# Two steps of attention scores between the tiles of W2, and a new order around the last value product and the first block of W1

### What is the reference?

```python
xn = _layernorm(x)
# attention part, on h = layernorm(xn) * g + b
scores = where(allowed, q k^T / sqrt(8), -inf)     # 0 <= i - j < 128
attn_out = softmax(scores) @ v @ WO + bO
ssm_out = states @ Cw                              # s = A * s + h @ Bw
g = sigmoid(h @ Wg + bg)
x1 = xn + g * attn_out + (1 - g) * ssm_out
s = x1 + gelu(layernorm(x1) @ W1 + b1) @ W2 + b2
# experts, on nf = rmsnorm(bf16(xn)); top 2 of 8
act = g * sigmoid(1.702 g) * (lin + 1)             # of nf @ mlp1_weight
ffn = xc + sum_e w_e * (act_e @ mlp2_weight[e] + mlp2_bias[e])
x = x + s * silu(ffn)
```

### Which lines change?

On TensorE, `share(0)` and `up(1)` are issued behind the last value product instead of ahead of it, and `maxima_out` behind the turning of the attention output. `up(2)` is issued ahead of Wo's product, the turning of h2 ahead of the down product of expert 5, and `mlp_up(0)` ahead of the down product of expert 6. The first two steps of the next sequence's scores (`EARLY = 2`) are issued behind the second and the third tile of W2. The product of the states (`AT_STATES`) goes from step 0 to step 2, the turning of h0 (`AT_H0`) from step 2 to step 3, and the sum behind W2 (`AT_SUM`) from half-step 1 to half-step 3.

On ACT, the copy of the attention output comes ahead of the first expert's linear half, the eviction of h2T between the two halves of expert 7, and the four scalings to h0 behind the second exponential of a sequence, instead of behind the whole sequence before. What is computed is the same.

```diff
-AT_STATES, AT_H0, AT_Q, AT_K, AT_U, AT_V, AT_G, AT_C = 0, 2, 4, 6, 8, 10, 12, 14
+AT_STATES, AT_H0, AT_Q, AT_K, AT_U, AT_V, AT_G, AT_C = 2, 3, 4, 6, 8, 10, 12, 14
-AT_SUM = 1
+AT_SUM = 3
+EARLY = 2
+AT_SCALE = 1
...
                 pe.wait_ge(expert_sb.sem, 6)
+                for n in range(EARLY):
+                    scores(0, 0, n, 0)
+                    scores(0, 0, n, 1)
...
                 for n in range(NCH + 4):
-                    if n < NCH:
+                    if EARLY <= n < NCH:
                         scores(b, q, n, 0)
                         scores(b, q, n, 1)
...
-                        if n == NCH + 1:
+                        if n == NCH + 2:
                             pe.wait_ge(*done(exp_ok, b))
+                            if nxt:
+                                pe.wait_ge(*done(mx_ok, b + 1))
                             share(0)
-                            if nxt:
-                                maxima_out(b + 1)
                             up(1)
...
                     turn_out(b, NS - 1)
+                    if nxt:
+                        maxima_out(b + 1)
...
                     turn4(bank(7), lambda t: ao[:, t]).then_inc(aoT_ps.sem, 1)
+                    up(2)
...
                     for e in range(2, E):
-                        up(e)
+                        if e >= 3:
+                            up(e)
                         share(e)
...
-                        down(e - 2)
                         if e == 7:
...
                             turn4(bank(6), lambda t: h2[:, t]).then_inc(h2T_ps.sem, 1)
+                        down(e - 2)
+                    mlp_up(0)
                     down(E - 2)
-                    mlp_up(0)
...
                             mm = nc.tensor.matmul(bank_t(6)[:, t], hid[:, j, P * t:P * (t + 1)], w2[:, j], start=j == 0, stop=j == NJ - 1)
+                        if nxt and 1 <= t <= EARLY:
+                            scores(b + 1, 1 - q, t - 1, 0)
+                            scores(b + 1, 1 - q, t - 1, 1)
...
                         nc.scalar.activation(to, src, ACT.Exp, scale=SCALE).then_inc(exp_ok.sem, 1)
+                    if nx2 and n == AT_SCALE:
+                        for t in range(NT):
+                            norm_h(b + 2, t)
...
                 if main:
-                    evict_lin(0)
                     act.wait_ge(*done(pv_ps, b))
                     act.wait_ge(*done(ott_ps, b, 1))
                     nc.scalar.activation(ot[:], bank(6), ACT.Copy).then_inc(ot_ok.sem, 1)
+                    evict_lin(0)
                     evict_gate(0)
...
                             evict_lin(e)
+                            if e == 7:
+                                act.wait_ge(*done(h2T_ps, b))
+                                act.wait_ge(*done(w1_ps, b - 1))
+                                nc.scalar.activation(h2T[:], bank(6), ACT.Identity, bias=cols["ln2_b"][:], scale=cols["ln2_g"][:]).then_inc(h2T_ok.sem, 1)
                             evict_gate(e)
...
-                if nx3:
-                    for t in range(NT):
-                        norm_h(b + 3, t)
...
-                        if main and step == 2 * AT_STATES + 3:
+                        if main and step == 2 * AT_STATES + 2:
                             states_in()
```

More of the change, by code:

```diff
@@ L963, in prologue @@
                 cT_in(0)
-                for t in range(NT):
-                    norm_h(2, t)
             def body(b, q):
@@ L1060, in body @@
                                 nc.scalar.activation(h2[:, t], x1[:, t], ACT.Identity, bias=b3n[:, t:t + 1], scale=r3[:, t:t + 1]).then_inc(h2_ok.sem, 1)
[L1061 to L1064, removed]
                     for j, k in enumerate((6, 0, 1, 2)):
```

### Where does the old version spend its time?

How to read it: one execution, slowest core, us unless ns; L and a number is a source line. 1 busy time by engine, 2 the same in 40 slices (tenths; PEclk the granted TensorE clock), 3 DMA queues, 4 the chain that set the end, 5 groups by cost and what they waited for, 6 DMA issues and landing times.

```text
span 945.2 us, 37694 instructions
## 1 busy us (share of the span) xinstructions
PE 844.1 (89%) x15720; PEld 541.6 (57%) x15768; DVE 718.8 (76%) x1785; ACT 723.5 (77%) x1251; POOL 485.2 (51%) x786
## 2 busy tenths in 40 slices
PE   3569899999999999999999999999999999988987
PEld 2345655647565665756566575656657565664645
DVE  7567868879787787888778787878878787776535
ACT  5337787878788788888778788877888887776775
POOL 6417345382735548173653817365481736444262
PEclk9758999999999999999999999999999999999999
DMA  5942516132341614234261423426143242610101
GB/s 133 219 76 82 72 51 129 55 100 42 118 75 60 132 54 108 46 109 72 69 123 53 108 45 109 73 70 121 54 106 46 102 72 69 111 43 7 30 2 35
DMA packets 85597, 75.14 MB, mean 79 GB/s; under 512 B 9457, under 2 KB 79154, under 8 KB 85426
## 3 DMA queue, kind: packets, MB, share of 16 engines
q1 hardware_dynamic: 83346, 71.93, 34.0%
q10 hardware_dynamic: 2080, 0.79, 0.3%
HBM read 36.26 MB, written 30.15 MB: 70 GB/s over the span
## 4 chain that ended last, share of the span: by engine, by line
PE 63%; DVE 15%; ACT 9%; issue 7%; POOL 2%; DMA 2%; SPq 1%; POOLq 0%; DVEq 0%; ACTq 0%
PE ps L569 12%; PE ps L511 8%; PE ps L834 6%; PE ps L797 5%; PE ps L500 4%; PE ps L786 3%; DVE mx L1212 3%; PE ps L588 3%; DVE gc L1339 3%; DVE act_t L1359 2%; PE ps L526 2%; ACT lin L1024 2%; PE ps L727 2%; PE ps L583 2%; ACT ga L1028 2%
## 5 line engine op out<-in xcount | busy, mean ns | idle before, releaser
L1212 DVE TENSOR_REDUCE mx<-ps 128x2 f32<-128x320 f32 (+1 forms) x512 | 219.0, 467 | 114.6 <-PE ps L526 113.9
L994 ACT ACTIVATE pt<-ps 128x1024 f32<-128x1024 f32 (+1 forms) x256 | 233.5, 916 | 60.0 <-PE ps L500 56.6
L1478 POOL TENSOR_SCALAR_AFFINE_SELECT pt<-pt 128x512 f32<-128x512 f32 x256 | 162.5, 638 | 153.9 <-ACT pt L994 151.9
L511 PE MATMUL ps<-kd,qz 48*32 48x160 bf16 (+1 forms) x4096 | 147.7, 237 | 21.1 <-DVE mx L1212 11.5
L500 PE MATMUL ps<-qz,kd 51*32 51x256 bf16 (+1 forms) x4096 | 157.0, 262 | 1.6 <-ACT pt L994 1.0
L786 PEld LDWEIGHTS ps<-m,act_t 128*128 128x128 f32 x1024 | 126.7, 191 | 47.8 <-DVE act_t L1359 36.3
L786 PE MATMUL ps<-m,act_t 128*128 128x128 f32 x1024 | 143.3, 283 | 10.8 <-DVE act_t L1359 8.8
L569 PE MATMUL ps<-pt,va 128*32 128x256 f32 (+1 forms) x2048 | 149.3, 366 | 2.7 <-POOL pt L1481 1.2
L511 PEld LDWEIGHTS ps<-kd,qz 48*32 48x32 bf16 x4096 | 76.9, 91 | 120.4 <-issue 67.2
L1481 POOL TENSOR_SCALAR_AFFINE_SELECT pt<-pt 128x512 f32<-128x512 f32 x192 | 122.2, 637 | 0.0
L1024 ACT ACTIVATE lin<-ps,mbias 128x512 f32<-128x512 f32 x128 | 87.4, 683 | 36.6 <-DVE act_t L1359 18.8
(11 more groups left out here) (187 smaller groups left out, 1619.1 us busy)
## 6 DMA issues: line engine op xcount, KB each, us to landing
qz<-qk_parts SPq DMA_DIRECT2D x32, 384.0 KB, 6.7
kd<-qk_parts SPq DMA_DIRECT2D x32, 384.0 KB, 10.1
qk_parts<-qp SPq DMA_DIRECT2D x16, 384.0 KB, 3.1
qk_parts<-kp SPq DMA_DIRECT2D x16, 384.0 KB, 2.8
xl<-L_attn_x SPq DMA_DIRECT2D x16, 256.0 KB, 3.7
qk_parts<-qp SPq DMA_DIRECT2D x16, 256.0 KB, 3.1
qk_parts<-kp SPq DMA_DIRECT2D x16, 256.0 KB, 2.9
xnr<-xn SPq DMA_DIRECT2D x16, 256.0 KB, 2.5
```

The costliest lines, as they stand in the source:

```text
L511: nc.tensor.matmul(ps[QG * c:QG * (c + 1), 4 + par, w * pr:w * (pr + 1)], qz[q][rows, 2 * g + pr, P * i + QG * c:P * i + QG * (c + 1)], kd ...
L994: nc.scalar.activation(to, src, ACT.Exp, scale=SCALE).then_inc(exp_ok.sem, 1)
L1212: nc.vector.tensor_reduce(mx[:, i, HG * g + pr:HG * (g + 1):2], src, AX.X, ALU.max).then_inc(mx_ok.sem, 1)
L1478: sel1 = nc.gpsimd.affine_select(out=pt[:, s, :, 0:P], in_=pt[:, s, :, 0:P], compare_op=ALU.is_ge, fill=0.0, base=0, pattern=[[0, HG], [1, ...
```

### How long did it take before?

| what | value |
|---|---|
| time, median of 3 runs | 944.48 us (943.18 to 944.85) |
| the profiled execution's own time | 946.94 us |
| its span | 945.2 us |
| PE / DVE / ACT / POOL busy | 89% / 76% / 77% / 51% |
| chain of waits, share of the span | PE 63%, DVE 15%, ACT 9%, without a releaser 7% |
| two successive starts of W2's product in the chain | 452.83 us and 507.43 us |

### Did it help?

Run time went down by 2.9%.

The changed kernel takes 916.48 us (median of 4 runs, 915.74 to 917.65), the kernel before 943.83 us beside it (943.18 to 944.85): a ratio of 0.971, with a 95% interval of 0.9694 to 0.9727, or 27.4 us less. The profiled execution took 917.65 us, its span is 915.9 us.

A forecast was written before the change was run, and what follows sets the result against it. The prediction took the kernel as bound by TensorE, with short waits at its handovers. Four gains sum to 1.8 us a sequence, over 15 handovers 27 us, from 944.5 to about 918 us, between 904 and 935.

The forecast's parts named there:

- The last value product sooner: At the turning of the attention output's second half: the 0.72 us wait for ScalarE's copy is covered, 0.6 us a sequence.
- up(2) ahead of Wo's product: Third expert's up product fills Wo's 0.69 us wait for aoT; busy VectorE passes on only the earlier start, 0.1 us.
- W1's first block into the 0.46 us gap ahead of expert 6's down product: Ahead of TensorE's unbroken run through W1 and W2: the block fills the idle gap, h2T being evicted earlier, 0.4 us.
- Two steps of scores between W2's tiles: Behind W2: maxima run under W2, so TensorE's 0.53 and 0.28 us waits and some smaller ones go, 0.7 us net.
- the new wait for s1: At the turning of h0, with s1 now later: a new short wait, already counted in the 0.7 us net.
- smaller waits: Behind W2: some waits besides the 0.53 and 0.28 us ones also go, counted within the 0.7 us net.
- The feared loss: VectorE and ScalarE not free for early scores, sum behind W2 held up: 0.5 us lost a sequence, about 952 us; slower 0.06.

The follow-up runs named there:

- the value part alone: Kernel before with only the last value product ahead of share(0) and up(1), maxima_out later and the output copy earlier; 931.24 us against 947.10 us, ratio 0.983.

### Why the time of the prediction was right and two of its terms were not

The main cause of the 27.4 us is the new order around the last value product. Before, TensorE waited 0.72 us in every sequence until ScalarE had copied the attention output. With share(0) and up(1) issued behind the last value product, that copy runs under them. This part alone took the kernel to 931.24 us where the kernel before took 947.10 us beside it (ratio 0.983, against 0.971 of the whole change), and shortened the stretch of every sequence that ends at Wo's product from 8.33 to 7.45 us.

The prediction named four gains in a sequence, added them to 1.8 us and forecast 918 us, between 904 and 935. Measured were 1.67 us a sequence (from 55.05 to 53.38 us) and 916.48 us. It picked the right handovers, but that the total came so close was in part luck: two of its terms were too small and two too large, and most of what was still short fell in stretches for which it had counted nothing.

- **The last value product sooner, 0.6 us forecast.** The mechanism was right and the size too small: the stretch up to Wo's product was 0.86 us shorter with the whole change and 0.88 us with this part alone. The forecast counted most of the 0.72 us wait. It missed that the last two value products take less time together, 0.79 us, than they had apart, 0.57 and 0.40 us.
- **up(2) ahead of Wo's product, 0.1 us forecast.** Right in kind. up(2) holds TensorE for 0.43 us, but only 0.17 us of it reached the end: with up(2) alone put back, the stretch from Wo's product to W2 took 18.14 us where the changed kernel took 17.97 us. The work behind it runs through VectorE and ScalarE, so what counts is how much sooner their chain gets on.
- **W1's first block into the 0.46 us gap ahead of expert 6's down product, 0.4 us forecast.** Too large: with the block and the turning of h2 alone put back, the same stretch took 18.17 us, 0.20 us more. The forecast said that the block fills the gap, and that step failed. TensorE still waits 0.47 us at this place, for the copy of h2T where it had waited for expert 6's product. The work behind the gap starts sooner only by the distance between the two releasers: 12.65 us after Wo's start in the changed kernel, 12.85 us with this part put back.
- **Two steps of scores between W2's tiles, 0.7 us forecast.** The largest error: the stretch from W2 to the projection of q fell by 0.24 us, from 10.40 to 10.16 us. The two waits of 0.53 and 0.28 us did go. But the forecast took the new wait for s1 (VectorE's sum of the states' product and the input) as short, and it is 0.55 us; 0.81 - 0.55 is 0.26 us. VectorE has s1 in line behind a maximum whose scores TensorE makes after the states. With s1 one half-step sooner the wait vanished, the stretch took 9.63 us, and the kernel 911.73 us. The "smaller waits" of the forecast show nowhere in this stretch. VectorE's 2.33 us of idle time behind W2 were no measure of the gain either: TensorE's own two waits, 0.81 us, were what could be won there, and with s1 sooner 0.77 us were.

The four terms as measured make 0.86 + 0.17 + 0.20 + 0.24 = 1.47 us. Another 0.2 us fell in the attention steps, a stretch that varied by as much among kernels that hardly differ there (17.64 to 17.94 us). That part is not settled. Nor did the forecast have the start: in the two traces fifteen handovers hold 25.9 us of the 29.3 us between the spans, and 3.4 us lie ahead of the first start of W2. About half of those are the first sequence's own share of the same gains: its stretch up to Wo's product went from 8.53 to 7.34 us, and the one from there to W2 from 18.74 to 18.35 us. The rest was not traced to a cause.

The feared loss did not come. No sign shows that ScalarE's four scalings to h0 behind the second exponential held anything up: no wait of the matmuls for an exponential is among TensorE's larger waits in the changed kernel.

The Trainium skill, on the page Perfetto Trace Analysis, Optimization Strategy, advises finding the gaps on the engine that binds and the semaphore that ends each. The two traces agree: the fall of TensorE's idle time makes 22.7 to 27.1 us of the 29.3 us between the spans, where the range comes from records that the trace of before lacks. The Trainium skill, on the same page, Identifying the Most-Contended Engine, calls matmul busy time a bad measure of how close a kernel is to its limit, and prefers the share of peak arithmetic and the busy time of the weight loads. No run here measures the distance to a limit. The traces do show that neither busy time is a measure of the work alone: with the same products, the matmuls' went from 844.1 to 841.9 us (records missing in the first of them make the fall look smaller than it is), and the weight loads' from 541.6 to 547.1 us.

### What carries over to other kernels?

When an engine waits for a copy of its own last product, look for work already ready that is issued ahead of that product, and issue it behind; here 0.75 us of such work, a share product and an up product, covered a 0.72 us wait whole. When work is moved into a gap, ask what that work itself waits for: the gain is the distance between the old and the new releaser, not the length of the gap. When a step is moved, follow its consumer on every other engine: here one maximum ahead of the sum s1 took back two thirds of what the scores between W2's tiles could win, 0.53 of 0.77 us.

### What did the runs show of the hardware?

An idle stretch can be a missing record. The list of groups of the kernel before, and that of the changed kernel:

```profile
L727 PE MATMUL ps<-nfT,m 128*128 128x512 bf16 x208 | 65.9, 380 | 4.4 <-issue 2.7
```

```profile
L732 PE MATMUL ps<-nfT,m 128*128 128x512 bf16 x256 | 76.3, 380 | 0.0
```

The trace of the kernel before has 208 of the 256 up products and books 4.4 us of idle time ahead of them. That of the changed kernel has all 256 and none, and so has that of the kernel with the value part alone, in which the first up product stands where it stood before. So the wait of 0.30 us that the kernel before seems to have ahead of its first up product is, at least for the most part, no wait.

TensorE also stops now and then for 0.6 to 1.2 us in the attention steps for nothing that a semaphore shows. In the trace of before, behind the first sequences, there are five such stops, such as this one:

```profile
521.40 0.21 PE L526 MATMUL ps<-edge,identb 64*32 64x128 bf16 x1 [0.76 <-issue]
```

The ends of all five came 2.4 to 2.7 us after the start of a packet on the queue for instructions, this one after 518.80 us. In the other seven traces the same holds for all 23 stops of 0.5 us or more behind the first 100 us: they end 2.2 to 3.0 us after such a packet. The queue has 125 packets in a trace, so 0.8 us behind each make up 11% of the changed kernel's span (an estimate from these numbers), and chance would not put all 23 there. That suggests late instructions; no run tested it. If so, it is one reason why the attention steps vary from sequence to sequence.
